# Attention scores in fp32 from four row groups of 32 partitions, without scatter DMAs, and new instruction orders

### What is the reference?

```python
h = layernorm(x)                               # x: [4, 1024, 256]
q = h @ Wq + bq                                # 16 heads of 16
k, v = h @ Wk + bk, h @ Wv + bv                # 2 groups of 16 (8 query heads share one)
scores[b,g,r,s,w] = q[b,g,r,s] . k_pad[b,g,s+w]   # w in 0..63, keys s-32 .. s+31
x = x + (softmax(scores) @ v_window) @ Wo + bo
h = layernorm(x)
gate = top-6-of-16 softmax router(h), normalised
x = x + sum_e gate[:, e] * (h @ expert_w[e])   # 16 experts, 256 x 256 each
```

### Which lines change?

q and k are projected with weight columns laid out in the host, so that four heads come out on four row groups of 32 partitions (row 0 of a group takes the maximum and its 1, rows 1 to 16 the head, rows 24 to 31 of k a part of v). Scores are fp32 products with 32 rows each. The scatter DMAs, the splits of q and k and the bias products are gone. The negated maxima are turned by two fp32 transposes into PSUM and VectorE adds them to q (QM). S and SF/ST share one PSUM tile of four banks, `a_ps`. All five orders are new; the fillers in mid-kernel are gone, 20 at the start remain; the loads of the expert weights move from ScalarE's queue to SyncE's; `bo` is added by GpSimd (BO).

```diff
-        s_ps = ps("s_ps", [P, PER_GROUP, P])
-        st_ps = ps("st_ps", [P, PER_TILE, 512])
+        a_ps = ps("a_ps", [P, RG, 512])
...
-                if kind == "QL":
-                    u, part = k // PARTS, k % PARTS
-                    c, g = u // GROUPS, u % GROUPS
-                    sp.wait_ge(q_done[part], u + 1)
-                    for s in Q_SLOTS[part]:
-                        sp.dma_start(qst[s:ROWS:NP, g * PER_GROUP:(g + 1) * PER_GROUP, toks(c)], qp[:, part, g, toks(c)]).then_inc(q_in[u], 16)
-                if kind == "ML":
...
+                if kind == "K":
+                    c, g = k // GROUPS, k % GROUPS
+                    pe.wait_ge(w_loaded[g], 16)
+                    wait_xT(pe, c)
                     for kc in range(KC):
+                        last = nc.tensor.matmul(eb[:, 0:CHUNK_LEN[c]], w_cols(g, kc, 0, P), xT[:, kc, CHUNK_COLS[c]], start=(kc == 0), stop=(kc == KC - 1))
+                    last.then_inc(k_full, 1)
                 if kind == "Q":
...
+                    for i, j in enumerate(sets):
+                        for kc in range(KC):
+                            last = nc.tensor.matmul(eb[:, i * n:(i + 1) * n], w_cols(g, kc, (1 + j) * P, P),
+                                                    xT[:, kc, HALF + toks.start:HALF + toks.stop], start=(kc == 0), stop=(kc == KC - 1))
...
                 if kind == "S":
-                    pe.wait_ge(q_in[u], 16 * NP)
-                    for h in range(PER_GROUP):
-                        for s in range(QBLOCKS):
-                            at = t * P + s * QB
-                            last = nc.tensor.matmul(s_ps[s * QB:(s + 1) * QB, h, 0:KEYS], qst[0:ROWS, g * PER_GROUP + h, at:at + QB],
-                                                    kst[0:ROWS, g, at:at + KEYS], start=True, stop=True)
+                    wait_a(tag)
+                    wait_k(pe, t, g)
+                    wait_q(pe, t, g)
+                    for j in range(SETS):
+                        for s in range(P // QB):
+                            at = t * P + s * QB
+                            for b in range(RG):
+                                last = nc.tensor.matmul(a_ps[grp(s), b, j * KEYS:(j + 1) * KEYS], q[grp(b), g, j, at:at + QB],
+                                                        kst[grp(b), g, at:at + KEYS], start=True, stop=True)
...
                 if kind == "MT":
+                    for j in range(SETS):
+                        last = nc.tensor.transpose(mb[:, j * P:(j + 1) * P], nm[:, k % 2, j, :], ident[:, :])
...
+                if kind == "QM":
+                    nc.vector.tensor_tensor(qm[:, k % 2, :, :], misc_bank(("MT", k))[:, 0:SETS * P].rearrange("p (j n) -> p j n", j=SETS),
+                                            q[:, g, :, t * P:(t + 1) * P], ALU.add).then_inc(qm_done, 1)
...
                 if kind == "ST":
-                    pe.wait_ge(m_in[k % 2], 16 * MAXPARTS * (k // 2 + 1))
                     for s in range(PER_TILE):
                         at = t * P + s * SUB
-                        last = nc.tensor.matmul(st_ps[:, s, :], kst[:, g, at:at + P],
-                                                qst[:, g * PER_GROUP:(g + 1) * PER_GROUP, at:at + SUB], start=False, stop=True)
+                        for b in range(RG):
+                            last = nc.tensor.matmul(a_ps[:, b, s * P:(s + 1) * P], kst[grp(b), g, at:at + P],
+                                                    qm[grp(b), k % 2, :, s * SUB:(s + 1) * SUB], start=False, stop=(s == PER_TILE - 1))
```

More of the change, by code:

```diff
@@ L23 @@
 PER_TILE = P // SUB
-PAIRS = PER_GROUP // 2
+RG = 4
 QB = 32
-QBLOCKS = P // QB
+SETS = PER_GROUP // RG
 KEYS = QB + WINDOW
+PAIRS = RG
 ROW_TILES = (P, P, P, P, P // 2)
[L33 to L45, removed]
+CHUNK_ROWS = ((0, 1), (2,), (3, 4))
+CHUNK_COLS = (slice(0, 2 * P), slice(2 * P, 3 * P), slice(3 * P, HALO))
+CHUNK_LEN = tuple(c.stop - c.start for c in CHUNK_COLS)
+CHUNK_OF_TILE = (0, 1, 2, 2)
+LN1_GROUPS = ((0, 2), (2, 3), (3, 5))
 VW = 3 * HD + 1
@@ L53 @@
 HUGE = 3e38
-V0 = ROWS
-R0, R1 = P + V0, P + V0 + EXPERTS
-KV_COLS = GROUPS * P
+ROW_K, ROW_V = 1, 24
+GW = P + SETS * P
+W_SMALL = KC * GW
+W_BK, W_BQ, W_EDGE = W_SMALL, W_SMALL + GROUPS, W_SMALL + GROUPS + GROUPS * SETS
+W0_ALL = W_EDGE + 2
+W1_ALL = W_SMALL + KC * EXPERTS
+B_ALL = DIM + EXPERTS
 EG = EXPERTS // 2
@@ L124, with nth, nth_of, acc_after @@
     ("F", 0), ("F", 1), ("F", 2), ("F", 3), ("F", 4), ("F", 5), ("F", 6), ("F", 7), ("F", 8), ("F", 9), ("F", 10), ("F", 11), ("F", 12), ("F", 13),
[11 rows of a table removed]
-]
[L139 to L152, removed]
[9 rows of a table added]
+]
+M_RING = [tag for tag in PE_ORDER if tag[0] in ("VT", "MT", "PV", "OT", "WO", "X2T", "LG")]
+E_RING = [tag for tag in PE_ORDER if tag[0] in ("K", "Q", "M") or tag[0] == "T" and tag[1] > 0]
+A_RING = [tag for tag in PE_ORDER if tag[0] in ("S", "SF")]
+def nth(order, tag):
+    return [t for t in order if t[0] == tag[0]].index(tag) + 1
+def nth_of(order, kind, member, tag):
+    return [t for t in order if t[0] == kind and member(t[1])].index(tag) + 1
+def acc_after(tag):
+    n = 0
+    for t in DVE_ORDER:
+        n += {"M": 2, "MA": 1}.get(t[0], 0)
+        if t == tag:
+            return n
+def r_after(t, step):
+    return len([k for kind, k in DVE_ORDER[:DVE_ORDER.index(("R", t * 10 + step)) + 1] if kind == "R" and k % 10 < R_STEPS])
+def build(nc, x_in, w0_in, w1_in, wo_in, rows_in, ew, out):
     with ExitStack() as ctx:
@@ L256, in build @@
[L256 to L258 removed]
+        xn_ready, t_full, xT_act, xT_dve = sem("xn_ready"), sem("t_full"), sem("xT_act"), sem("xT_dve")
+        q_full, q_done, k_full, k_done = sem("q_full"), sem("q_done"), sem("k_full"), sem("k_done")
+        vt_full, v1_done, v_rest, v2_done, v3_done = sem("vt_full"), sem("v1_done"), sem("v_rest"), sem("v2_done"), sem("v3_done")
@@ L285, in full, with misc_bank, e_bank, unit_bank @@
-        def full(tag):
-            return misc_full[USE[tag][0]]
-        def free(tag):
-            return misc_free[USE[tag][0]]
-        def rk_of(g):
-            return rk[0:ROWS, g * HALO:(g + 1) * HALO]
+        wg = (w0, w1)
+        def misc_bank(tag):
+            return misc[:, M_RING.index(tag) % 2, :]
+        def e_bank(tag):
+            return e_ps[:, E_RING.index(tag) % 2, :]
+        def unit_bank(k, half):
+            if k == LAST_M and half == 1:
+                return a_ps[:, 0, 0:DIM]
+            return e_bank(("M", k))[:, half * DIM:(half + 1) * DIM]
@@ L294, in chunks, with grp, w_cols @@
+        def grp(b):
+            return slice(b * QB, (b + 1) * QB)
         def chunks(t):
             return t.rearrange("p (c n) -> p c n", c=KC)
-        def toks(c):
-            return slice(c * QCOLS, (c + 1) * QCOLS)
-        def bq_c(g):
-            return wq[:, W_BQ + g:W_BQ + g + 1]
-        def e_bank(k, q):
-            if k == TILES * EG - 1 and q == 1:
-                return st_ps[:, 0, 0:DIM]
-            return e_ps[:, k % 2, q * DIM:(q + 1) * DIM]
+        def w_cols(g, c, first, n):
+            at = c * GW + first
+            return wg[g][:, at:at + n]
@@ new lines, in bq_c, with q_units, k_unit, q_tokens @@
+        def bq_c(g, j):
+            at = W_BQ + g * SETS + j
+            return w0[:, at:at + 1]
+        def q_units(t, g):
+            return [("Q", 2 * t + g)] if t < 2 else [("Q", 4 + 2 * g), ("Q", 5 + 2 * g)]
+        def k_unit(t, g):
+            return ("K", GROUPS * CHUNK_OF_TILE[t] + g)
+        def q_tokens(k):
+            t = k // GROUPS
+            return slice(t * P, (t + 1) * P) if k < 4 else slice(2 * P, BLOCK)
+        def wait_q(engine, t, g):
+            engine.wait_ge(q_done, max(nth(ACT_ORDER, u) for u in q_units(t, g)))
@@ new lines, in wait_k, with wait_low, wait_expert @@
+        def wait_k(engine, t, g):
+            engine.wait_ge(k_done, nth(DVE_ORDER, k_unit(t, g)))
+        def wait_low(engine, k):
+            if ("PL", k) in POOL_ORDER:
+                engine.wait_ge(pl_pool, nth(POOL_ORDER, ("PL", k)))
+            else:
+                engine.wait_ge(pl_dve, nth(DVE_ORDER, ("PL", k)))
+        def wait_expert(engine, e):
+            if ("E", e) in POOL_ORDER:
+                engine.wait_ge(e_low_pool, nth(POOL_ORDER, ("E", e)))
+            else:
+                engine.wait_ge(e_low_dve, nth(DVE_ORDER, ("E", e)))
@@ L309, in build, with wait_xT, wait_unit @@
+        def wait_xT(engine, c):
+            engine.wait_ge(xT_act, nth(ACT_ORDER, ("TC", c)))
+            if c == 0:
+                engine.wait_ge(xT_dve, 1)
+        def wait_unit(engine, k):
+            if k % EG in BY_ACT:
+                engine.wait_ge(e_read_act, nth(ACT_ORDER, ("M", k)))
+            else:
+                engine.wait_ge(acc_seq, acc_after(("M", k)))
         block = ctx.enter_context(nc.Block())
@@ L366, in _ @@
             for tag in POOL_ORDER:
                 kind, k = tag
+                if kind == "UP":
```

(249 more changed lines are left out.)

555 lines of the change are left out of this document (218 added, 337 removed), and 69 rows, old and new, of tables (ACT_ORDER, DVE_ORDER, PE_ORDER, POOL_ORDER).

### What does the profiler show before the change?

One profiled execution on the slowest core, in us unless ns is written; L12 is line 12 of the kernel. 1 busy time (PEld: TensorE's weight loads), 2 busy tenths in 40 slices (PEclk: granted clock), 3 DMA queues, 4 the chain that ended last, 5 costly groups with the idle time before them and its releaser, 6 DMA issues. The chain is left out here.

```text
span 125.4 us, 2320 instructions; the slowest of 8 cores (118.6 to 125.4 us)
## 1 busy us (share of the span) xinstructions
PE 102.0 (81%) x824; PEld 72.5 (58%) x824; DVE 80.3 (64%) x208; ACT 55.0 (44%) x111; POOL 57.0 (45%) x66
## 2 busy tenths in 40 slices
PE   3950998960597786999699999978999999898980
PEld 2730763730463444575367866656787888576870
DVE  4322877760279849769779979997837425940272
ACT  0080168664045794879593683106320353025200
POOL 6730204105022658689944969910652245404550
PEclk9999599996579999999968999999999999999999
DMA  3999703589711345000000000001000100010001
GB/s 85 194 257 320 250 27 105 93 234 351 138 28 27 46 149 172 1 7 1 0 0 5 0 0 3 3 0 42 0 5 0 42 0 0 0 42 0 0 0 42
DMA packets 7054, 8.37 MB, mean 67 GB/s; under 512 B 962, under 2 KB 5634, under 8 KB 7044
## 3 DMA queue, kind: packets, MB, share of 16 engines
q10 hardware_dynamic: 2116, 5.52, 15.3%
q1 hardware_dynamic: 4928, 2.72, 8.4%
HBM read 6.11 MB, written 0.52 MB: 53 GB/s over the span
## 5 line engine op out<-in xcount | busy, mean ns | idle before, releaser
L878 PE MATMUL e_ps<-we_h,x_h 128*128 128x512 f32 x62 | 26.2, 423 | 2.4 <-DVE xn L710 1.5
L878 PE MATMUL e_ps<-we_h,x_l 128*128 128x512 f32 x62 | 24.6, 397 | 0.0
L878 PE MATMUL e_ps<-we_l,x_h 128*128 128x512 f32 x62 | 24.4, 394 | 0.0
L387 POOL TENSOR_TENSOR prob_l<-prob,prob_h 128x1024 f16<-128x1024 f32 x8 | 17.3, 2165 | 7.1 <-ACT prob_h L483 7.1
L383 POOL TENSOR_TENSOR we_l<-we_raw,we_h 128x512 fp32r<-128x512 f32 x8 | 10.4, 1310 | 13.4 <-ACT we_h L466 13.4
L512 ACT ACTIVATE rq<-e_ps,gate 128x256 f32<-128x256 f32 x28 | 11.9, 470 | 10.4 <-PE e_ps L878 7.2
L710 DVE SCALAR_TENSOR_TENSOR xn<-e_ps,gate,xn 128x256 f32<-128x256 f32 x24 | 11.6, 482 | 6.0 <-PE e_ps L878 5.2
L878 PEld LDWEIGHTS e_ps<-we_h,x_h 128*128 128x128 f32 x62 | 11.6, 187 | 6.5 <-issue 1.5
L403 POOL TENSOR_TENSOR vT<-vT,rq 128x512 f32<-128x512 f32 x8 | 10.3, 1291 | 8.4 <-ACT rq L512 8.4
L878 PEld LDWEIGHTS e_ps<-we_h,x_l 128*128 128x128 f32 x62 | 11.8, 190 | 2.7
L878 PEld LDWEIGHTS e_ps<-we_l,x_h 128*128 128x128 f32 x62 | 11.8, 191 | 1.9
(11 more groups left out here) (129 smaller groups left out, 192.2 us busy)
## 6 DMA issues: line engine op xcount, KB each, us to landing
we_raw<-ew ACTq DMA_DIRECT2D x8, 512.0 KB, 9.6
qst<-qp SPq DMA_DIRECT2D x24, 64.0 KB, 2.3
x<-x_in ACTq DMA_DIRECT2D x1, 512.0 KB, 3.5
out<-rk SPq DMA_DIRECT2D x4, 128.0 KB, 1.7
wq<-wq_in ACTq DMA_DIRECT2D x1, 258.0 KB, 5.3
xh<-x_in SPq DMA_DIRECT2D x1, 256.0 KB, 3.2
xh<-x_in SPq DMA_DIRECT2D x2, 128.0 KB, 6.4
wkv<-wkv_in ACTq DMA_DIRECT2D x1, 256.0 KB, 6.9
```

The costliest lines, as they stand in the source:

```text
L387: nc.gpsimd.tensor_tensor(prob_l2[:, k % 2], prob2[:, k % 2], prob_h2[:, k % 2], ALU.subtract).then_inc(pl_done, 1)
L878: last = nc.tensor.matmul(e_ps[:, k % 2, :], x[:, c, rows], w[:, 2 * g:2 * g + 2, c, :], start=(n == 0), stop=(n == len(parts) - 1))
```

### How fast was the old version?

| | before |
|---|---|
| time, median of 3 | 127.55 us |
| span of the profiled execution (slowest core, 1) | 125.4 us; all cores 118.6 to 125.4 |
| mean granted TensorE clock of core 1 | 0.944 |
| busy TensorE / VectorE / ScalarE / GpSimd | 102.0 / 80.3 / 55.0 / 57.0 us |
| TensorE busy, 25 to 30 / 30 to 35 us | 2.17 / 2.30 us, clock 0.94 / 0.50 |
| first / last exponential of the scores starts | 38.9 / 62.5 us |
| VectorE copy and maximum of one unit of scores | 0.43 and 0.69 us |

### Faster or slower?

The edit saved 7.8% of the run time.

The kernel takes 117.49 us (median of four, 116.71 to 119.24) where the kernel before takes 127.39 us on the same chip: a ratio of 0.922, 95% interval 0.911 to 0.934.

The account below looks back on a forecast made before the run. TensorE was taken to set the end: 16.4 us at most taken back, less 12.5 us added work, gives some 4 us; with the unit chain, 4 to 9. It was put at 7 us, 120.5 us, range 115.5 to 126.0.

Parts of the forecast that it names:

- the first step: TensorE in the attention: only partly usefully busy, the second score unit standing 5.5 us for the scatter DMAs of q.
- the chain that was to confirm it: Attention's eight score units in turn: 38 us from a start near 20 us, also pointing to 4 to 9 us gained.
- I take back the 5.5 us: Second score unit on TensorE: its 5.5 us wait for q's scatter DMAs, starting at 32.70, goes.
- About 2 us of bias products and waits for maxima: TensorE in the attention: removing bias products and waits for the maxima saves about 2 us.
- The filler 8.9 us so far as real work can stand in their place: TensorE's identity products: up to 8.9 us of busy time regained where real work replaces them.
- The added TensorE work, 12.5 us: TensorE: projections 4.0 us more, score products 7.5 us more, turning the maxima in fp32 about 1 us.
- Eight units of an estimated 4.7 us in a chain: Scores, VectorE passes and exponential through shared banks: 38 us, last exponential ending near 58 instead of 63.5.
- VectorE and ScalarE lose some 6 us each of splitting: Splits of q and k: some 6 us less per engine, earlier first expert products, TensorE's remaining gaps filled.
- The rival, that fp32 products in different row groups overlap only two by two: TensorE scores: 24 us instead of 12, inside the shared-bank chain, kernel about 131 us; slower overall given 0.09.

### Why was the prediction right, and where its sum was off?

Forecast were 120.5 us with a range of 115.5 to 126.0; measured were 117.49 us. The direction held, and so did the first step, that TensorE loses time in the attention because its scores wait for DMAs. Of the sum, several terms missed, some too large and some too small, and the chain that was to confirm it did not come; that the forecast is only 3 us off is in part luck. The half clock, a part of the loss, stands nowhere in it.

- **The main cause.** With the scatter DMAs of q and the DMAs of the maxima both taken out of the kernel before, the zeros for their rows written early and nothing else in its orders changed, it took 120.3 us against 128.9 (ratio 0.942); the whole change gives 0.922. So about three quarters of the gain is that no step of the attention waits for a DMA, and that TensorE's clock does not fall in such a wait: the stretch from 30 to 35 us had 2.30 us of TensorE work at a granted clock of 0.50 before, and 4.19 us at 1.00 after. The rest, some 2% with intervals that overlap, was not taken apart.
- **"I take back the 5.5 us" of the wait for the scatters.** The row that it read gives no DMA as the end of the wait, only "issue"; the times of the DMAs do. The scatter that this unit needed last was issued at 23.8 us, just behind three expert loads, and landed at 32.6; the scores started at 32.70. An earlier one landed in 2.0 us. The wait is thus a DMA of 2 us that met 1.5 MB of loads. Without the scatters alone the ratio was 0.980, 2.6 us of 128.5 by it and 4.2 us by the medians: less than 5.5, as another wait came up.
- **"About 2 us of bias products and waits for maxima."** Too small, and the costliest step of the sum. Taking the maxima's DMAs out beside the scatters brought the ratio from 0.980 to 0.942, near 5 us. In the kernel before, most of that wait is invisible: the units stood later anyway, behind the scatters. Once these were gone, the second scores of the first unit were seen waiting 1.0 to 2.0 us for the maxima, and on the slowest core the clock fell to 0.50 behind it. A wait that ends second shows no time in the profile until the first is taken away.
- **"The filler 8.9 us so far as real work can stand in their place."** Taken as available time, this is wrong in the old order: without them the kernel before took 130.6 us against 128.5, at 0.50 of the clock from 30 to 50 us, and in the kernel without scatters their removal brought nothing either. They filled waits and held the clock. In the new kernel real work stands in those places, and the clock is 1.00 from 20 to 75 us without them.
- **The added TensorE work, 12.5 us.** Too large: real TensorE work grew by 8.1 us, with the bias products, which the prediction counted on the other side, already taken off. The scores were put at 12 us for four row groups side by side and took 7.9: the products differ in the column groups of the array too (their outputs go to four different sets of 32 partitions), not only in the row groups. The Trainium skill, TensorE: Matmul & The Clock Gate, section "Part 3: Packing small matmuls — row/col tiling", states 10.6 times the speed for sixteen 32 x 32 tiles of 512 columns. Here, the 48 us that the prediction worked out for one after another became 7.9 us, 6 times; so the trace agrees on both directions overlapping, not on the size, with products of 96 columns. The projections were put at 4.0 us more and cost 6.0 (9.5 to 15.5 us), part of it at a clock of 0.70 from 10 to 15 us. The second scores with the constant products in front of them, for which the sum had nothing, grew by 1.4 us (9.6 to 11.0).
- **Eight units of an estimated 4.7 us in a chain, so that "the last exponential ends near 58".** Wrong. It starts at 63.2 us, as late as before (62.5), and ends at 64.2. From the first exponential at 20.7 us to the eighth are seven steps of 6.1 us each and not 4.7: in TensorE's order the projections, the value products, output projections and first expert products stand between them. TensorE's waits for the four banks that both kinds of scores now share are small (0.4 us for the exponential, 0.6 us for the maximum). The gain is not an earlier end of the attention but that less of everything else is left then: at 66 us one output projection instead of three.
- **"VectorE and ScalarE lose some 6 us each of splitting, which lets the first expert products start earlier."** The sizes held (80.3 to 72.5 us and 55.0 to 49.1), and the first expert product starts at 51.5 to 54.8 us over the cores instead of 56.0 to 62.8. But with only the DMAs taken out and all the splitting kept it starts at 53.2 to 55.0, so the earlier start is mostly due to the DMAs.
- **The rival, that fp32 products in different row groups overlap only two by two,** so that the scores cost 24 us and the kernel 131, did not come; 7.9 us for all the scores rule it out.

### What carries over to other kernels?

In this kernel, where each step of the attention takes 1 to 3 us, a DMA between two steps cost its landing (2.0 us at best), then what the loads in flight added (up to 8.8 us in all), and then the clock. Bringing operands to their partitions by the layout of the weights was worth 8 us of extra TensorE work. Price the wait that comes second as well as the one that the profile shows. Do not count fillers as free time: first see what clock holds without them, and replace them by real work in the order.

### What did the runs show of the hardware?

- A single DMA hop can cost the whole gain: with copies of 64 KB put on the way of q in the kernel after, the first scores waited 10.8 us behind expert loads in flight, and 4.4 us with half of these held back; a later unit then waited 7.2 us beside the loads that had been put off. Scatters of 64 KB in the kernel before landed in 2.0 us while few loads ran, and in up to 8.8 us beside them.
- The half clock outlasts its cause: in the kernel before without its mid-kernel fillers, a 5.9 us wait was followed by a granted clock of 0.50 up to about 53 us, although TensorE was busy 3.8 to 4.2 us of every five from 35 to 50 us.
- A GpSimd memset of 3.5 us held a VectorE cast that started 0.14 us after it for 3.65 us instead of 0.42. The Trainium skill, GPSIMD Engine Reference, section "Specifications", says that GpSimd shares its SBUF interfaces with VectorE, with contention for VectorE instructions in a 2-port mode or with two SBUF inputs; the trace agrees that the two contend, and no run shows which mode the cast was in. On a core where the cast ended before the memset began, it took 0.42 us.
- The same waits hit the cores unevenly. In the kernel before, the scatter that the second unit of scores waits for was issued at 21.2 us on one core and landed in 5.7 us, so that the unit started at 27.0; on another it was issued at 23.8 us, took 8.8 us, and the unit started at 32.7. The spans are 119.7 and 125.4 us. The slowest core is what is timed, so a wait that varies costs more than its mean.
